# Transposing x from a bf16 copy in DRAM instead of from the residual's buffer

## The edit

A DRAM tensor `xbf` gets a bf16 copy of x, in 8 conversions of 4 DMAs each, put among the conversions of the weights. Both `xbm` and the transposes into `xT` read this copy. The transposes now wait for the conversion of their sub-tile and for the last matmul that read `xT`, and no longer for `xbm`. The residual addition waits for the load of `xbm`. The conversion of sub-tile 0 comes first in GpSimd's queue.

```diff
+    xbf_d = nc.dram_tensor("xbf", [SEQ, T, DM], BF16, kind="Internal").ap()
...
     def emit_conversions():
+        def xconv(sg, gated):
+            st_, stt = divmod(sg, NST)
+            ch = mkch(f"cc_x_{sg}")
+            for c in range(NCH):
+                r0 = stt * ST + c * 128
+                prog.op("gpsimd",
+                        lambda g, d=xbf_d[st_, r0:r0 + 128, :],
+                        z=x_in[st_, r0:r0 + 128, :]: g.dma_start(out=d, in_=z),
+                        waits=([(ch_xt, 4 * 16)] if gated else []),
+                        inc=ch, inc_n=16)
+            conv_ready["x"][sg] = (ch, NCH * 16)
+
+        xconv(0, False)
+        for c in range(NCH):
+            prog.op("gpsimd",
+                    lambda g, d=xbm[:, c * DM:(c + 1) * DM],
+                    z=xbf_d[0, c * 128:(c + 1) * 128, :]:
+                        g.dma_start(out=d, in_=z),
+                    waits=[conv_ready["x"][0]], inc=ch_xc, inc_n=16)
+        xcast_done[0] = ch_xc.n
...
+        nxt_x = [1]
         for key, src, dst, n, mwait in plans:
...
+            n_x = 3 if key == "wd" else 1
+            for _ in range(n_x):
+                if nxt_x[0] < N_SUBTILES:
+                    xconv(nxt_x[0], True)
+                    nxt_x[0] += 1
...
     def emit_xcast(sg):
-            xsrc = x_in[s, st * ST + c * 128: st * ST + (c + 1) * 128, :]
+            xsrc = xbf_d[s, st * ST + c * 128: st * ST + (c + 1) * 128, :]
...
-                    waits=[(ch_v, g["xbm_v"]), (ch_xt, g["xbm_t"])],
+                    waits=[(ch_v, g["xbm_v"]), conv_ready["x"][sg]],
                     inc=ch_xc, inc_n=16)
...
     def emit_A(sg):
-        xc_val = emit_xcast(sg)
+        emit_xcast(sg)
         for c in range(NCH):
...
-            sview = xbm[:, c * DM:(c + 1) * DM].rearrange(
-                "p (j f) -> p j f", j=NJ)
+            sview = xbf_d[s, st * ST + c * 128: st * ST + (c + 1) * 128,
+                          :].rearrange("p (j f) -> p j f", j=NJ)
             prog.op("scalar",
                     lambda s_, d=dview, z=sview: s_.dma_start(
                         out=d, in_=z, transpose=True),
-                    waits=[(ch_xc, xc_val), (ch_m, g["xT"])],
+                    waits=[conv_ready["x"][sg], (ch_m, g["xT"])],
                     inc=ch_xt, inc_n=16)
...
                     waits=[(ch_m, m_wave), (ch_od2[wl], g_work[wl]),
-                           (ch_v, g_stat[wl])], inc=ch_v)
+                           (ch_v, g_stat[wl]), (ch_xc, xcast_done[sg])],
+                    inc=ch_v)
...
-    emit_xcast(0)
     emit_conversions()
+    emit_xcast(0)
     a_gen = emit_A(0)
```

More of the change, by code:

```diff
@@ L220, in build_nc @@
                   "wg": [None] * NMI_F, "wu": [None] * NMI_F,
-                  "wd": [None] * NMI_F}
+                  "wd": [None] * NMI_F, "x": [None] * N_SUBTILES}
     def chof(tag):
@@ L243, in emit_conversions @@
                     conv_ready[key][mi] = (ch, (c1 - c0) * 16)
+            n_x = 3 if key == "wd" else 1
[3 more added lines that the diff above has]
+                    nxt_x[0] += 1
+        while nxt_x[0] < N_SUBTILES:
+            xconv(nxt_x[0], True)
+            nxt_x[0] += 1
     wq_cval = {}
@@ L299, in build_nc @@
              kphi=0, kvb=0, eb_r=0, denr=0, denc=0, stat_v=0, stat_s=0,
-             runs_p=0, concat_ready=0, xbm_t=0, eb_s=0)
+             runs_p=0, concat_ready=0, eb_s=0)
     g_stat = [0, 0]
@@ L335, in emit_A @@
                         out=d, in_=z, transpose=True),
-                    waits=[(ch_xc, xc_val), (ch_m, g["xT"])],
+                    waits=[conv_ready["x"][sg], (ch_m, g["xT"])],
                     inc=ch_xt, inc_n=16)
         xt_val = ch_xt.n
-        g["xbm_t"] = ch_xt.n
         for ci in range(3):
@@ L827, in emit_BCD @@
         g_work[wl] = ch_od2[wl].n
+    emit_conversions()
     emit_xcast(0)
-    emit_conversions()
     a_gen = emit_A(0)
```

## What the kernel has to compute

```python
def _attn(x, w_qkv, w_out, alpha, beta):            # x: [16, 2048, 1024] f32
    q, k, v = split(x @ w_qkv, 3)                   # 16 heads of 64
    q, k = elu(q) + 1, elu(k) + 1
    # two decays per head, sigmoid(alpha) and sigmoid(beta):
    # inclusive scan over time, run[t] = d * run[t-1] + z[t], of z = k*v and z = k
    out_f = q * run_kv_f / sum(q * run_ks_f)        # the sum is over a head
    out_s = q * run_kv_s / sum(q * run_ks_s)
    return concat([out_f, out_s]) @ w_out           # 2048 -> 1024
x = layernorm(x + _attn(x, ...))
h = silu(x @ wg.T) * (x @ wu.T)                     # 1024 -> 3072, int weights / 127
x = layernorm(x + h @ wd.T)
```

## Where the time went without the edit

| | before |
|---|---|
| median of 2 runs | 2785.11 us (2766.7 and 2803.53) |
| profiled execution, its own time | 2770.6 us |
| its span on the slowest core | 2769.0 us |
| granted clock of TensorE, over the cores | 0.851 to 0.859 of full speed |
| busy: PE, DVE, ACT, POOL | 64%, 30%, 19%, 13% |
| DMA traffic of the core | 307.67 MB, 111 GB/s over the span |

### Profiler output for the unedited kernel

One profiled execution on the slowest core, in us unless ns is written; L12 is line 12 of the kernel. 1 busy time (PEld: TensorE's weight loads), 2 busy tenths in 40 slices (PEclk: granted clock), 3 DMA queues, 4 the chain that ended last, 5 costly groups with the idle time before them and its releaser, 6 DMA issues.

```text
span 2769.0 us, 21187 instructions; the slowest of 8 cores (2730.6 to 2769.0 us)
## 1 busy us (share of the span) xinstructions
PE 1758.7 (64%) x7298; PEld 731.5 (26%) x7298; DVE 832.5 (30%) x994; ACT 537.4 (19%) x574; POOL 369.2 (13%) x276
## 2 busy tenths in 40 slices
PE   0122265787378855787477855877477845777686
PEld 0000022333133322333133322333133312333232
DVE  0222313423234213333234213333234223333111
ACT  0011103221123113221123013221123112221111
POOL 7211101111111101111011101111012101111000
PEclk9655678998699978998699978998699978999898
DMA  8999444324532354324632354314633354314433
GB/s 113 125 126 125 70 117 136 100 64 133 153 100 80 91 135 136 109 59 133 148 109 85 92 133 129 107 57 138 156 99 95 89 131 127 105 54 131 139 107 110
DMA packets 260491, 307.67 MB, mean 111 GB/s; under 512 B 90659, under 2 KB 172580, under 8 KB 258596
## 3 DMA queue, kind: packets, MB, share of 16 engines
q1 hardware_dynamic: 175396, 235.00, 28.6%
q0 software_dynamic: 8192, 37.76, 11.1%
q10 hardware_dynamic: 76800, 33.57, 5.2%
HBM read 310.42 MB, written 46.14 MB: 129 GB/s over the span
## 4 chain that ended last, share of the span: by engine, by line
PE 49%; DVE 15%; ACT 12%; DMA 7%; issue 6%; POOL 4%; another core or an unknown queue 4%; ACTq 2%; DVEq 0%; POOLq 0%; SPq 0%
PE C_ps L688 10%; PE D_ps L688 9%; PE A_ps L361 8%; DVE runs L499 6%; PE C_ps L573 4%; PE D_ps L573 4%; PE C_ps L740 3%; PE B_ps L740 3%; PE A_ps L740 3%; PE D_ps L740 3%; ACT sgb L698 3%; POOL denr L378 2%; DVE denc L396 2%; DMA xbm<-x 2%
## 5 line engine op out<-in xcount | busy, mean ns | idle before, releaser
L688 PE MATMUL C_ps<-y1T,wg_buf 128*128 128x512 bf16 x1536 | 388.9, 411 | 283.3 <-ACT sgb L698 130.1
L361 PE MATMUL A_ps<-xT,wq_buf 128*128 128x512 bf16 x1024 | 286.7, 443 | 291.0 <-DMA xT<-xbm 138.3
L521 POOL TENSOR_TENSOR runs<-qb,runs 128x1024 f32<-128x1024 f32 x64 | 148.7, 2343 | 1696.3 <-DVE states_sb L508 1696.3
L688 PE MATMUL D_ps<-y1T,wu_buf 128*128 128x512 bf16 x1536 | 347.1, 379 | 1.4 <-DVE hbuf L705 0.5
L705 DVE TENSOR_TENSOR hbuf<-D_ps,sgb 128x1024 bf16<-128x1024 f32 x96 | 117.6, 1224 | 579.4 <-ACT sgb L698 579.4
L688 PEld LDWEIGHTS C_ps<-y1T,wg_buf 128*128 128x128 bf16 x1536 | 154.8, 104 | 513.9 <-issue 374.7
L361 PEld LDWEIGHTS A_ps<-xT,wq_buf 128*128 128x128 bf16 x1024 | 112.1, 112 | 467.5 <-issue 391.1
L573 PE MATMUL C_ps<-wo_buf,concat 128*128 128x512 bf16 x512 | 167.2, 411 | 94.1 <-DVE concat L415 61.8
L698 ACT ACTIVATE sgb<-C_ps,cv_sb 128x1024 bf16<-128x1024 f32 x96 | 106.9, 1113 | 522.8 <-PE D_ps L688 441.5
L688 PEld LDWEIGHTS D_ps<-y1T,wu_buf 128*128 128x128 bf16 x1536 | 149.4, 98 | 185.4 <-issue 7.0
L390 PE MATMUL B_ps<-denr,bones_sb 128*128 128x512 bf16 x128 | 52.5, 503 | 224.3 <-POOL denr L378 181.1
(11 more groups left out here) (69 smaller groups left out, 1220.6 us busy)
## 6 DMA issues: line engine op xcount, KB each, us to landing
wq_buf<-wq_s SPq DMA_DIRECT2D x192, 256.0 KB, 3.0
wg_buf<-wg_s SPq DMA_DIRECT2D x192, 256.0 KB, 3.0
wu_buf<-wu_s SPq DMA_DIRECT2D x192, 256.0 KB, 4.2
wd_buf<-wd_s SPq DMA_DIRECT2D x384, 128.0 KB, 2.3
wo_buf<-wo_s SPq DMA_DIRECT2D x256, 128.0 KB, 2.8
out<-work ACTq DMA_DIRECT2D x64, 256.0 KB, 5.8
xbm<-x POOLq DMA_DIRECT2D x32, 256.0 KB, 6.1
wq_s<-wq POOLq DMA_DIRECT2D x24, 256.0 KB, 28.9
```

Of the source, the lines that this page charges most:

```text
L361: t.matmul(o, a, b, start=f1, stop=f2),
L521: lambda v, q_=qv, r_=kvpart: v.tensor_tensor(r_.rearrange("p (o t) -> p o t", o=2), q_, r_.rearrange("p (o t) -> p o t", o=2), OP.mult),
L688: t.matmul(o, a, b, start=f1, stop=f2),
```

## Timing with the edit

Faster: a run takes 3.3% less time than it did.

| | before | after |
|---|---|---|
| ratio of times, after to before | | 0.9665, 95% interval 0.9621 to 0.9708 |
| profiled execution, its own time | 2770.6 us | 2668.4 us |
| its span on the slowest core | 2769.0 us | 2666.8 us |
| idle time of TensorE ended by the transposes into xT | 138.3 us | none |
| first product of sub-tile 0 starts at | 63.9 us | 74.0 us |

The change makes the kernel 3.35% faster, 93 us of 2770. Unless it says otherwise, traces are read on the slowest core of each profile. A passage is the step of TensorE from stage B of one sub-tile to stage A of the next; there are seven.

A forecast was written before the change was run, and what follows sets the result against it. TensorE was taken as bound by a chain of waits behind stage B: residual addition, load of x, transposes. 138 + 7 - 23 = 122 us, from 2770.6 to about 2650 us; predicted 2655 us, 8 in 10 between 2625 and 2700.

The forecast's parts named there:

- All 138.3 us come back: Transposes into xT behind stage B: freed from the residual's buffer they run during B, ending TensorE's idle 138.3 us, 19.8 us each.
- Without the pause the first 16 matmuls save about 1 us: First 16 matmuls after the wait: 4.9 us against 3.6 us for later ones, so about 1 us per sub-tile, 7 us.
- The conversions cost 20 us beside stages A and B of sub-tile 0: At the start: 7 more conversions of x slow the weight loads while DMA engines are busy, put at 20 us.
- the longer way of the first x 3 us: At the start of sub-tile 0: the first x takes a longer way, put at 3 us lost.
- 67 were forecast: GpSimd's queue at the start: 7.3 MB more conversions take about 67 us more, mostly beside stages A and B of sub-tile 0.
- Transposes out of DRAM could end after stage B: Strongest way to slower: slow transposes end after B each time; with 67 us of conversions, about 2850 us; slower by over 2%: 0.03.

## Review

### Why the prediction was right, and which terms were off

The main cause of the gain is that the transposes of the next sub-tile no longer wait for the buffer that the residual addition of the current one holds. Before, TensorE stood idle 138.3 us, seven times 19.8 us, until these transposes had landed; after, no wait of TensorE ends with them. With that one wait put back the kernel took 1.0086 of the time before, and with a second buffer and nothing else it took 0.9507, which is 137 us less.

- *All 138.3 us come back, because the transposes can run during stage B and the layernorm moves with the products.* Right. From the first product of sub-tile 1 to the end the kernel became 119.5 us shorter, where six pauses had been 118.5 us, and the pause before sub-tile 1 is gone as well.
- *Without the pause the first 16 matmuls save about 1 us, 7 us in all.* This term was right at its place, and too small there, but it did not reach the end. The first 48 products behind a passage took 92.3 us in seven passages before and 75.9 us after, 16.4 us less (14.7 us on the mean of the eight cores). At the passage that the prediction read, the granted clock of TensorE had been 0.55 of full speed in the pause and 0.89 over the products behind it; without the pause it is 1.00 over them. What was won there went again: the stretches from the first gate product of a sub-tile to the first product of the next (for the last one, to the end), without the pauses, grew from 2019.9 to 2038.3 us (2011.7 to 2030.6 us on the mean of the cores). TensorE was busy 23 us longer in them, at granted clocks of 0.90 to 0.92 where 0.91 to 0.93 had been granted, and the first products wait 4.9 us for their own weights. This goes with the pause and not with the copy: the same stretches take 2025.6 us (mean of the cores) with a second buffer and 2003.1 us with the wait put back. Why less was granted no run shows. Of the 7 us about 1 us arrived.
- *The conversions cost 20 us beside stages A and B of sub-tile 0, and the longer way of the first x 3 us.* This is the term that was too small: 37 us were lost at the start in the profiled executions (36 us on the mean of the cores), and the distance to the kernel with two buffers is 44 us, 15 us more or less. The reason was right. The conversions kept the DMA engines full until about 385 us, some 75 us longer than before (67 were forecast), and that reached into stage B of sub-tile 0, which waited 16.5 us for its weights (0.4 us before) and whose 128 matmuls took 46.5 us against 42.4 us, at a granted clock of 0.72 over the stage against 0.88. With 24 of the 28 later conversions left out that wait was gone and the kernel took 18.5 us less. The prediction named the weight loads of stages A and B, but set 20 us for them without a row that showed how long stage B would wait. The conversions are not the whole of it: the kernel with two buffers, which has none, lost 8.8 us at the start too (mean of the cores). That figure is rough, since two profiled executions of the changed kernel differ by 7 us at this point.
- *The first x costs 3 us more.* It delayed the first product by 10.1 us on the slowest core, 7.0 us on the mean of the cores. But with the first x loaded as before, sub-tile 1 began only 2.3 us earlier (2.1 us on the mean) and the ratio stayed at 0.9665. At that point 3 us were about right; what it costs at the end is not settled by that run, whose interval is 16 us to either side.
- *Transposes out of DRAM could end after stage B.* They did not. They became slower, 8.0 us from issue to landing (median) against 3.4 us, and up to 30.5 us while the conversions ran, but they had the length of stage B, 35 us and more. With the old wait put back, and so behind stage B again, they landed in 4.0 us (median); out of the second buffer in SBUF, but during stage B, they took 6.2 us. Most of the slowdown is the company they run in, and the source has a smaller part.

The sum was 138 + 7 - 23 = 122 us; the profiled executions differ by 102 us and the ratio gives 93 us. Of the 20 us between 122 and 102, 14 us are the start (37 us for 23) and 6 us the faster first products that did not reach the end. Both errors made the forecast too short, and neither hid the other.

The Trainium skill, page "DMA: Bandwidth & Descriptors", section "Issuing engines are not separate DMA queues", says that DMAs issued by the scalar, sync and GpSimd engines run on the same 16 DMA engines and interleave. The traces agree: while conversions of GpSimd's queue ran, TensorE waited 16.5 us for loads of wo on SP's queue, and when the conversions were moved later, the transposes of y1 on ACT's queue took 5.9 us to land (median, slowest core) instead of 3.3 us.

### What to carry to other kernels

A buffer with two readers, one early and one late, ties the next tile's early reader to the present tile's late one; look in the chain of waits for a load that follows the late reader, and count the pause once per tile. Giving the two tiles a buffer each removed the whole pause, 137 us, while a second copy in DRAM removed the same pause and gave about 44 us of it back. Here 7.3 MB of conversions, added to a stretch in which the DMA engines were full, made that stretch some 75 us longer, and their price was set by the stage that ran at its end; moved elsewhere they met transfers on the chain of waits and cost more. And a few microseconds won on matmuls behind a pause need not reach the end: compare whole sub-tiles, not the first products.

### What the runs showed of the hardware that was not expected

- The same transposes take very different times by their company: 3.4 us from issue to landing (median) after stage B, 6.2 to 8.0 us during stage B, 30.5 us at most beside the conversions.
- A load of 256 KB that reads bf16 and does not cast was quicker than one that casts from f32, and so reads twice the bytes: 4.2 against 7.3 us in the chain of waits, 3.8 us in the median with the old wait put back, against 6.1 us in the kernel before. The shorter load accounts for the pause of 17.6 us, and not 19.8 us, with the old wait put back, and so for most of the difference between the 24 us that this kernel lost to the kernel before and the 37 us of the start.
- Conversions moved behind the load of x cost more (waits longer by 50.5 us on the slowest core, 29.5 us on the mean) than the same conversions at the start (18.5 us).
- Without the pauses the first 48 products behind each passage took 10.8 us in place of 12.2 to 13.7 us, at a granted clock of 1.00 for 0.89 where it was read, but the rest of the seven sub-tiles took 18.4 us longer at granted clocks about 0.01 lower.
